# GpSimd's third mask ahead of its bias parts, and tile 1's count, mean, transposes and combination ahead of later key groups

### What does this kernel compute?

```python
def graph_part(x, adj):                       # 3327 rows of 256, adj 3327 x 3327 of 0 and 1
    xn = layernorm(x)
    mask = (adj > 0)
    agg = mask @ xn / max(sum(mask, axis=1), 1)
    combined = concat([xn @ W_self + b_self, agg @ W_nb + b_nb])
    return x + relu(combined @ W_comb + b_comb)

def expert_part(x):                           # 8 heads, 128 keys, the best 16
    xn = layernorm(x)
    q = (xn @ W_q).reshape(n, 2, 8, 128)
    sim = einsum('pbnhd,hkpd->pbnhk', q, keys)
    sx, sy = top16(sim[0]), top16(sim[1])
    scores, idx = top16(all sums sx[i] + sy[j])
    h = gelu(einsum('bnd,bnhkd->bnhk', xn, down_embed[idx]))
    h = softmax(scores) * h
    return x + einsum('bnhk,bnhkd->bnd', h, up_embed[idx])
```

### What was edited?

Four engine orders of the opening are changed; no operation is added, removed or resized. GpSimd: the first later bias part before tile 0's mean, and tile 2's whole mask before the last bias part. ScalarE: tile 1's `mean` ahead of `high_of_wsim(2)`, and `keep_lhs(1)` ahead of tile 0's first two `keep_sim`. VectorE: `count_neighbours(1, 1)` ahead of `low_of_wsim(0, 1)`. TensorE: `turn(1, 1)` ahead of tile 2's first aggregation, `combine(1)` with the wait for the bias ahead of tile 0's third key group.

```diff
--- before.py
+++ after.py
@@ -570,11 +570,11 @@
             rstd_of_x(4)
             first_bias_part()
             whole_mask(1, 1)
+            next_bias_part(0)
             mean_of(0)
             rstd_of(0)
-            next_bias_part(0)
+            whole_mask(2, 0)
             next_bias_part(1)
-            whole_mask(2, 0)
             residual(1, 1)
             mean_of(1)
             rstd_of(1)
@@ -807,14 +807,14 @@
             high_of_wsim(0, 1)
             high_of_wsim(1, 0)
             high_of_wsim(1, 1)
+            mean(1, 1)
             high_of_wsim(2)
             keep_wsim(6)
             keep_wsim(7)
             high_of_wsim(3)
-            mean(1, 1)
+            keep_lhs(1)
             keep_sim(0, 0, 0)
             keep_sim(0, 0, 1)
-            keep_lhs(1)
             relu(1)
             keep_sim(0, 0, 2)
             squares_of(1)
@@ -1105,10 +1105,10 @@
             first_x2t()
             keep_first_x2t()
             scale_wsim(2)
+            count_neighbours(1, 1)
             low_of_wsim(0, 1)
             low_of_wsim(1, 0)
             low_of_wsim(1, 1)
-            count_neighbours(1, 1)
             low_of_wsim(2)
             low_of_wsim(3)
             rank(0, 0, 1, 0)
@@ -1380,18 +1380,18 @@
             spread_bound(2)
             aggregate(1, 1, 16, T).then_inc(agg_done, 1)
             fold_sim(6)
-            pe.wait_ge(bias_in, 16)
             fold_sim(7)
             descend(0)
+            turn(1, 1)
             aggregate(2, 0, 0, 2)
             pe.wait_ge(fold_kept, 7)
             similar(0, (0,))
             pe.wait_ge(fold_kept, 8)
             similar(0, (1,))
-            turn(1, 1)
             aggregate(2, 0, 2, 4)
+            pe.wait_ge(bias_in, 16)
+            combine(1)
             similar(0, (2,))
-            combine(1)
             similar(0, (3,))
             aggregate(2, 0, 4, 20)
             turn_x2(1)
```

### What did one profiled run look like?

The page is one execution under the profiler, slowest core; times in us unless marked ns, Lnnn a source line. Parts: engine busy times, 40 slices in busy tenths (PEclk is TensorE's granted clock), DMA queues, the critical chain, the costliest instruction groups (busy, mean ns, idle before and its releaser), DMA issues.

```text
span 445.2 us, 11194 instructions
## 1 busy us (share of the span) xinstructions
PE 412.0 (93%) x2719; PEld 292.3 (66%) x2719; DVE 429.0 (96%) x3068; ACT 347.7 (78%) x635; POOL 344.3 (77%) x852
## 2 busy tenths in 40 slices
PE   1799999999999999999999999999999999996726
PEld 1679577776677667766776677667766776674315
DVE  5798989999999999999999999999999999999996
ACT  3855648998899889988998899888988898847631
POOL 5647175879888988888889888988898889787865
PEclk9999999999999999999999999999999999999758
DMA  8993724255325532552255325532553260000001
GB/s 277 383 421 124 304 79 166 113 179 188 99 93 191 190 91 102 190 188 89 106 191 189 97 95 190 190 102 91 191 190 100 90 215 27 24 1 13 14 12 37
DMA packets 21072, 62.70 MB, mean 141 GB/s; under 512 B 2395, under 2 KB 16526, under 8 KB 17806
## 3 DMA queue, kind: packets, MB, share of 16 engines
q1 hardware_dynamic: 21006, 61.98, 39.7%
HBM read 55.42 MB, written 3.41 MB: 132 GB/s over the span
## 4 chain that ended last, share of the span: by engine, by line
DVE 83%; PE 8%; SPq 2%; issue 2%; DMA 2%; ACT 1%; POOL 1%; POOLq 0%; ACTq 0%; DVEq 0%
DVE rest L927 23%; DVE s L922 18%; DVE s L932 17%; DVE rem L964 8%; DVE rem L954 8%; DVE top L959 5%; DVE top L945 3%; DMA raw<-in_adj_t 2%; PE sim_ps L1156 1%; PE sim_ps L1277 1%; PE agg_ps L1227 1%; PE agg_ps L1226 1%; PE agg_ps L1167 1%; PE agg_ps L1177 1%; SPq L256 1%
## 5 line engine op out<-in xcount | busy, mean ns | idle before, releaser
L1227 PE MATMUL agg_ps<-hi,mask 128*128 128x257 f16 x650 | 147.8, 273 | 0.0
L1226 PE MATMUL agg_ps<-lo,mask 128*128 128x256 f16 x625 | 140.9, 272 | 0.0
L927 DVE MATCH_REPLACE8 rest<-s,sim_sb 128x128 f32<-128x128 f32 x416 | 112.1, 296 | 0.0
L922 DVE MAX8 s<-sim_sb 128x8 f32<-128x128 f32 x416 | 91.4, 297 | 1.1 <-ACT sim_sb L684 1.1
L932 DVE MAX8 s<-rest 128x8 f32<-128x128 f32 x416 | 91.8, 298 | 0.0
L1277 PE MATMUL sim_ps<-wsim_hi,x2t_hi 128*128 128x512 f16 x208 | 79.8, 384 | 1.4 <-ACT sim_sb L611 0.9
L1277 PE MATMUL sim_ps<-wsim_lo,x2t_hi 128*128 128x512 f16 x208 | 79.6, 383 | 0.0
L684 ACT ACTIVATE sim_sb<-sim_ps,wsim_scale 128x512 f32<-128x512 f32 x104 | 68.3, 681 | 6.1 <-PE sim_ps L1283 6.1
L1227 PEld LDWEIGHTS agg_ps<-hi,mask 128*128 128x128 f16 x650 | 63.6, 98 | 12.5
L1226 PEld LDWEIGHTS agg_ps<-lo,mask 128*128 128x128 f16 x625 | 61.2, 98 | 7.3
L1283 PE MATMUL sim_ps<-wsim_hi,x2t_lo 128*128 128x512 f16 x208 | 62.5, 382 | 0.7 <-POOL x2t_lo L510 0.5
(11 more groups left out here) (171 smaller groups left out, 898.4 us busy)
## 6 DMA issues: line engine op xcount, KB each, us to landing
raw<-in_adj_t SPq DMA_DIRECT2D x25, 1664.0 KB, 7.2
x_cur<-in_x SPq DMA_DIRECT2D x25, 128.0 KB, 7.0
out_x<-out_sb SPq DMA_DIRECT2D x25, 128.0 KB, 6.5
xs_cur<-xs SPq DMA_DIRECT2D x24, 128.0 KB, 7.1
xs<-in_x SPq DMA_DIRECT2D x3, 768.0 KB, 7.7
x<-in_wq_t SPq DMA_DIRECT2D x4, 512.0 KB, 12.4
raw<-in_adj_t SPq DMA_DIRECT2D x2, 832.0 KB, 8.3
x<-in_keys_t SPq DMA_DIRECT2D x4, 256.0 KB, 13.2
```

What stands on the lines that cost most here:

```text
L922: done = [signal(dve.max(best[k][:, 0:8], sim_sb[:, b, q]), sb_) for k, q in enumerate(rows)]
L927: done[k] = signal(dve.match_replace(rest[:, k], best[k][:, 0:8], sim_sb[:, b, q], TAKEN), sb_)
L1226: pe.matmul(agg_ps[b][:, 0:D], mask[:, b, c], lo[:, c], start=False, stop=False)
L1227: mm = pe.matmul(agg_ps[b][:, 0:D + 1], mask[:, b, c], hi[:, c, 0:D + 1], start=(c == 0), stop=(c == T - 1))
```

### How long did it take before?

| | |
|---|---|
| time, median of 3 runs | 447.48 us (447.04 to 447.97) |
| the profiled execution | 447.0 us, its span 445.2 us |
| busy: TensorE, VectorE, ScalarE, GpSimd | 93%, 96%, 78%, 77% |
| the chain that ended last | VectorE 83%, TensorE 8% |
| VectorE's MAX8 of line 922, 416 of them | 91.4 us, idle before them 1.1 us in all |
| ScalarE's `aggn<-agg_ps` of line 650 (`mean`), 26 of them | 474 ns each |

### Faster or slower?

The edit hardly moved the run time (-0.25%).

The changed kernel takes 446.28 us (median of 11 runs, 445.88 to 446.51); the kernel before took 447.16 us beside it (11 runs). The ratio is 0.9975, with a 95% interval of 0.9967 to 0.9983: 0.25%, or about 1.1 us, faster. The two medians lie 0.88 us apart.

The account below looks back on a forecast made before the run. The prediction took the engines feeding each other to bound the opening, and VectorE (96% busy) everything from tile 1's ranking at 61.87 us on. Its sum was 447.48 - 0.75 = 446.7 us, range 445.9 to 447.6.

Parts of the forecast that it names:

- The collision: Opening: tile 2's earlier mask on GpSimd no longer holds VectorE's first low part, 3.53 us where three alike took 0.69 each.
- The path: Opening: dense TensorE work from 46.71 us sets tile 1's first scores, and their ranking at 61.87 us sets the end.
- VectorE's second scales: VectorE, opening: the second pair of scales comes 1 to 2 us sooner once the mask does not hold the low part.
- The bias part: GpSimd: the last bias piece ends 1.4 us later, near 42.5 us, but combine needs it only near 50.
- the cap: TensorE before its first key group: gains at most the 0.87 us of idling; tile 1's scores come 0.4 to 0.9 earlier.
- a change within 0.2%: Whole kernel: time within 0.2% of before, chance 0.52; faster by over 0.2% had 0.40.
- The mean and the transposes: Tile 1's mean (0.47 us, ScalarE) eats part of the gain; its transposes (about 0.44 us, TensorE) move into idle time.
- The rival: Opening: earlier mask holds VectorE's bound product, scales and high parts slip 1.3 us, mean adds 0.47: 448.0 us; no separate chance.

### Why was the prediction right, and where it was not?

**The main cause.** In the opening the folded query-key weights are split into high parts (ScalarE) and low parts (VectorE). In the kernel before, GpSimd's mask of the third tile (the whole mask of tile 2) ran against VectorE's first low part, which took 3.53 us. Freed, it takes 0.83 us. VectorE makes the second pair of scales and the expert product's input after that part; ScalarE had stood idle for 1.86 us until those scales came, and only then made the next high part and moved fold 6 out of PSUM; TensorE had idled 0.87 us for that fold and lost 0.23 us on the expert product. Both are gone, and tile 1's first ranking comes 1.10 us sooner, with 383.3 and 383.4 us from there to the end. With nothing changed in the kernel before but the mask held off until that low part was made, and so slightly later than before, the kernel took 445.93 us (ratio 0.9968); with GpSimd's order put back in the changed kernel it took 447.35 us (0.9996). The collision is therefore shown to be the cause. The runs show the hold itself, and that it goes when the two no longer meet; they do not show through what it works.

**The path was right.** The prediction said that TensorE's dense work sets tile 1's first scores, and these the end. With 1.79 us of matmuls that nobody reads added there, the changed kernel took 448.14 us; the ratio to the kernel before rose by 0.0038, 1.7 us. It also said that VectorE's second scales would come 1 to 2 us sooner, and they came 1.76 us sooner.

**The bias part was right, with a condition the prediction passed over.** It said that the last bias part ends 1.4 us later, and may, since the combination needs it only near 50 us. It ended 1.86 us later, counted from the start of GpSimd's mean of tile 0, partly because its last instruction took 1.19 us instead of 0.84. That this costs nothing is true only because the change also moves TensorE's wait for it. With GpSimd's two moves alone, TensorE waited 0.90 us for the bias DMA between two folds, and the kernel took 447.47 us (1.0002), with no gain. With GpSimd's moves and only that wait moved it took 446.39 us (0.9978). So the change has two parts that are needed together, and the prediction gave neither the moved wait nor its absence a price.

**The failed step is the cap.** "TensorE thus gains at most the 0.87" was too low: tile 1's first ranking came 1.10 us sooner in the trace. (The medians, 0.88 us apart, would not show this by themselves.) The prediction counted one idle time and left out the smaller loss of 0.23 us ahead of and in the expert product, which the same held low part caused. It then took 0.75 us as the likeliest gain, a bit inside the cap, because of the mean; measured were about 1.1 us by the ratio and 0.88 us by the medians. With that smaller gain it held a change within 0.2% the likelier outcome, and 0.25% was measured; the interval of 0.17 to 0.33% reaches over that border, so this is not a clear miss. The 446.28 us lie in its range.

**The mean and the transposes cancel.** The prediction had the mean of tile 1 (0.47 us) eat part of the gain and the transposes (about 0.44 us) fill idle time. Both came about and outweigh each other: leaving both, the count and the combination where they were, with only GpSimd's moves and the wait for the bias moved, cost nothing (446.39 us against 446.28, with ratios of 0.9978 and 0.9975, which can't be told apart). TensorE's first key group of tile 0 was 0.48 us earlier there, with the transposes behind it.

**The rival's mechanism happened and its price did not follow.** The strongest way to a slower kernel was that the earlier mask holds VectorE's 128x2 product of bounds. It did: 1.53 us in place of 0.25. Counted from the start of GpSimd's mean of tile 0, the first scales slipped by 1.28 us and the first high part by 0.94. But the second scales still came 1.76 us sooner (43.37 - 35.87 = 7.50 us after that start, against 44.77 - 35.51 = 9.26), ahead of ScalarE's need for them, so this delay was absorbed. The margin is small: TensorE's next step that needs the first scale began 0.13 us after that scale was ready. In the profile of the changed kernel with matmuls added later on, the mask's load landed late, the product took 2.13 us, TensorE waited 0.36 us for the scale behind it, and its first key group came 0.59 us later than in the changed kernel. So the rival can come true in part when that load is late.

The Trainium skill, page "SBUF — State Buffer", section "Who interferes with whom", says that a VectorE instruction with two SBUF inputs contends with a GpSimd instruction that reads SBUF, over a pair of ports that is an exclusive lock. The trace agrees as far as the times go: the low part (two SBUF inputs) took 3.53 us against 0.75 when the mask was held off, and the 128x2 product 1.53 against 0.25. The page also says that `tensor_reduce` never contends on this chip; the 128x1024 maximum took 1.21 us each time in all kernels, and two of them 2.33 us under tile 1's mask in the changed one.

### What carries over to other kernels?

An instruction that takes five times what its like takes is a lead, even on an engine that is not the bottleneck: look for what the neighbour engine runs in that time, and choose which instruction it meets, by order or by one wait. Before producing something later in exchange, look for the place where its consumer waits in its own fixed order, not where the data is used: here a wait for a DMA between two folds, ahead of the use of its data, took all of the gain. Look also at the load in front of what is moved earlier, since its slack goes first. And sum all the small waits behind one cause: here 0.87 and 0.23 us on TensorE both came back at the end.

### What was not expected of the hardware?

- A held instruction can begin ahead of what holds it. In the kernel before, the low part's record begins at 40.47 and the mask's at 41.09; yet the low part (0.75 us when free) lasted until 44.00. With a semaphore in front of the mask, and the small bias instruction still running beside it, the low part took 0.75 us. The mask may have claimed its access while the bias instruction before it was still shown as running; this is argued, not shown, and the profiler's spans on GpSimd are rough.
- Holding goes both ways. GpSimd's second mask block took 1.31 us before and 0.83 now, and the last bias instruction 0.84 before and 1.19 now, each time beside a low part of VectorE. That the low part is the reason is read from the overlap in time, and no run takes it away.
- A tiny instruction is held as well: a product of 128x2 numbers took 1.53 us, and 2.13 us in the profile with the added matmuls, where the mask began later after the mean of tile 0, having waited for its own load. It ended with the mask's first block both times (40.63 and 40.62, 40.87 and 40.86).
